# Rows of negated maxima made from PSUM, and two pairs of score banks instead of three, in a two-layer attention kernel

### What is the reference?

```python
def _L0_xattn_ref(value, key, query, mask, ...):      # value = key = ctx, query = x
    v, k, q = (heads(value) @ wv, heads(key) @ wk, heads(query) @ wq)
    scores = jnp.einsum('bqhd,bkhd->bhqk', q, k)
    scores = jnp.where(mask == 0, jnp.float32(-1e+20), scores)
    attn = jax.nn.softmax(scores / jnp.sqrt(jnp.float32(EMBED)), axis=-1)
    out = jnp.einsum('bhqk,bkhd->bqhd', attn, v).reshape(B, S, E)
    x = layernorm(out @ w_out + b_out + query, g1, beta1)
    ff = jax.nn.relu(x @ w_ff1 + b_ff1) @ w_ff2 + b_ff2
    return layernorm(ff + x, g2, beta2)

def _L1_xattn_ref(x, encoder_outputs, tgt_mask, ...):
    h = _layernorm(x, ln1_g, ln1_b)
    x = x + _mha(h, h, h, ..., tgt_mask)                            # layer 1
    h = _layernorm(x, ln2_g, ln2_b)
    x = x + _mha(h, encoder_outputs, encoder_outputs, ..., None)    # layer 2
    h = _layernorm(x, ln3_g, ln3_b)
    return x + jax.nn.relu(h @ ff_w1 + ff_b1) @ ff_w2 + ff_b2
```

### Which lines change?

There are four parts.

1. The reduction to maxima negates, `m_tok` itself is turned (8 rows instead of 16), and the split in high and low is done after the turn: ScalarE rounds the 8 rows into `nmT[:, s, 0]`, VectorE subtracts that from the rows in PSUM into `nmT[:, s, 1]`. Two DMAs send them, one for each part. `nmT` loses its index of the half (`hs`) and takes the part in its place. In layer 1 one step "ng" stays, which adds `nan_col`.
2. Two pairs of banks and four single ones, instead of three and two.
3. At the start the mask is loaded first on ScalarE's queue, all three raw copies of ctx are started by SyncE, and most of GpSimd's loads are planned behind the first query product.
4. A new `BONUS`: other lists of steps on every engine.

```diff
-BANK_PAIRS, BANK_ONES = 3, 2
+BANK_PAIRS, BANK_ONES = 2, 4
...
-BONUS = {('window', 'tensor'): 0.1, ('window', 'vector'): 0,
...
+BONUS = {('window', 'tensor'): 0, ('window', 'vector'): 0,
...
+        if n not in ("mask1", "xT1", "kraw1", "sides"):
+            first = first + [(T, ("qp", 0, 0, 0))]
         p.add(G, ("load", n, 0), "load", first, kb=kb, own=2 * COST[G, "load"] if n == "kraw1" else 0.0)
...
-                p.add(V, ("ng", l, s, hs), "ng", [(V, ("mx", l, s, hs, t, sp)) for t in range(TT) for sp in range(2)])
-                p.add(T, step, "nm", [(V, ("ng", l, s, hs))], takes=("one", step))
-                p.add(A, step, "nm", [(T, step)], gives=[("one", step)])
-                p.add(Y, step, "dma", [(A, step)], kb=NM_KB)
+                found = [(V, ("mx", l, s, hs, t, sp)) for t in range(TT) for sp in range(2)]
+                if l == 1:
+                    p.add(V, ("ng", l, s, hs), "ng", found)
+                p.add(T, step, "nm", [(V, ("ng", l, s, hs))] if l == 1 else found, takes=("one", step))
+                p.add(A, step, "nm", [(T, step), (Y, ("nm", l, s, 0) if hs else ("nm", l - 1, s, 1))][:2 if l or hs else 1])
+                p.add(V, step, "nm", [(A, step)], gives=[("one", step)])
+                p.add(Y, step, "dma", [(V, step, 0.45)], kb=NM_KB, own=0.55)
...
-        nm_tok = sb("nm_tok", [P, LANES, 2, TT, 16])
-        nmT = sb("nmT", [16, LANES, 2, S], F32R)
+        nmT = sb("nmT", [8, LANES, 2, S], F32R)
...
-                for r in (0, 1):
+                for r in range(R_ROWS):
                     sp.dma_start(*raw_pairs(r, 0, 1)).then_inc(landed["kraw0_first"], 16)
                 sp.wait_ge(raw_cleared, 2)
-                for r in (0, 1):
+                for r in range(R_ROWS):
                     sp.dma_start(*raw_pairs(r, 1, PAIRS)).then_inc(landed["kraw0"], 16)
...
-                        sp.dma_start(q_stack[R_ROWS + PARTS * R_MAX::PARTS * LOW_ROW, s, 4 * hs:4 * hs + 4].bitcast(F32),
-                                     nmT[:, s, hs].bitcast(F32)).then_inc(max_rows[s][hs], 16)
+                        for low in range(2):
+                            if not past("sp", evac(step).sem, evac_count(step, 1 - low)):
+                                sp.wait_ge(evac(step).sem, evac_count(step, 1 - low))
+                            first = R_ROWS + PARTS * R_MAX + PARTS * LOW_ROW * low
+                            sp.dma_start(q_stack[first::HROWS, s, 4 * hs:4 * hs + 4].bitcast(F32),
+                                         nmT[:, s, low].bitcast(F32)).then_inc(max_rows[s][hs], 16)
...
+                act.dma_start(mask0_raw, dram["mask0"].partition_broadcast(MAX_ROWS)).then_inc(landed["mask0"], 16)
+                act.dma_start(xT(0), dram["xT"][0].rearrange("p f t -> p (f t)")).then_inc(landed["xT0"], 16)
                 act.dma_start(col[:], dram["cols"]).then_inc(landed["cols"], 16)
-                act.dma_start(xT(0), dram["xT"][0].rearrange("p f t -> p (f t)")).then_inc(landed["xT0"], 16)
-                act.dma_start(mask0_raw, dram["mask0"].partition_broadcast(MAX_ROWS)).then_inc(landed["mask0"], 16)
-
-                act.wait_ge(raw_cleared, 1)
-                act.dma_start(*raw_pairs(2, 0, 1)).then_inc(landed["kraw0_first"], 16)
-                act.wait_ge(raw_cleared, 2)
-                act.dma_start(*raw_pairs(2, 1, PAIRS)).then_inc(landed["kraw0"], 16)
...
-                        nc.scalar.activation(nmT[:, s, step[3]], d.rearrange("p a q -> p (a q)")[0:16, 0:S], ACT.Copy
-                                             ).then_inc(ev, 2)
+                        before, sent = max_rows[s][1 - step[3]], 32 * (l + step[3])
+                        if not past("act", before, sent):
+                            act.wait_ge(before, sent)
+                        nc.scalar.activation(nmT[:, s, 0], d.rearrange("p a q -> p (a q)")[0:8, 0:S], ACT.Copy
+                                             ).then_inc(ev, 1)
...
-                        nc.vector.tensor_reduce(found, pair_ps[:, UNIT["pair", step]], AX.X, ALU.max
+                        nc.vector.tensor_reduce(found, pair_ps[:, UNIT["pair", step]], AX.X, ALU.max, negate=True
                                                 ).then_inc(taken(step).sem, 1)
...
-                        if l == 1:
-                            for t in range(TT):
-                                ins = nc.vector.tensor_scalar(high[:, t].bitcast(F32R), found[:, t], -1.0, nan_col[:, t:t + 1],
-                                                              ALU.mult, ALU.add)
-                        else:
-                            ins = nc.vector.tensor_scalar(high.bitcast(F32R), found, -1.0, None, ALU.mult)
-                        ins.then_inc(neg_hi.sem, 1)
-                        dve.wait_ge(neg_hi.sem, neg_hi.after(step))
-                        last = nc.vector.scalar_tensor_tensor(low, found, -1.0, high, ALU.mult, ALU.subtract)
-                        last.then_inc(neg_lo.sem, 1)
+                        for t in range(TT):
+                            found = m_tok[:, s, hs, t]
+                            ins = nc.vector.tensor_scalar(found, found, nan_col[:, t:t + 1], None, ALU.add)
+                        ins.then_inc(nan_added.sem, 1)
+                    elif kind == "nm":
+
+                        if not past("dve", ev, evac_count(step, 1)):
+                            dve.wait_ge(ev, evac_count(step, 1))
+                        nc.vector.tensor_tensor(nmT[:, s, 1], d.rearrange("p a q -> p (a q)")[0:8, 0:S], nmT[:, s, 0].bitcast(F32),
+                                                ALU.subtract).then_inc(ev, 1)
...
-                            mm = nc.tensor.transpose(dd[0:16, P * t:P * t + P], nm_tok[:, s, step[3], t], ident)
+                            mm = nc.tensor.transpose(dd[0:8, P * t:P * t + P], m_tok[:, s, step[3], t], ident)
```

More of the change, by code:

```diff
@@ L106 @@
            "ff2_0": 1024, "ff2_1": 1024, "qkv1": 768, "qkv2": 768, "wo": 512}
[L107 to L110, removed]
+WIRE_FREE_AT = 8.0
+FREE_AT = {"tensor": 5.5, "vector": 7.2, "scalar": 5.4, "gpsimd": 5.0, "sync": 5.4}
+LANDS = {**{("tensor", ("qp", 0, 0, c)): 5.5 for c in range(PAIRS)},
+         **{("scalar", ("kt", 0, 0, c)): 8.3 if c else 7.2 for c in range(PAIRS)}}
 ADD_ON = {(s, c): "gpsimd" if s or c else "vector" for s in range(LANES) for c in range(PAIRS)}
@@ new lines @@
```

(56 more changed lines are left out.)

1 line of the change is left out of this document (removed), and 2 rows, old and new, of the table COST.

### What did one profiled run look like?

How to read it: one execution, slowest core, us unless ns; L and a number is a source line. 1 busy time by engine, 2 the same in 40 slices (tenths; PEclk the granted TensorE clock), 3 DMA queues, 4 the chain that set the end, 5 groups by cost and what they waited for, 6 DMA issues and landing times.

```text
span 218.0 us, 3915 instructions; the slowest of 8 cores (213.4 to 218.0 us)
## 1 busy us (share of the span) xinstructions
PE 192.9 (88%) x1564; PEld 133.7 (61%) x1564; DVE 152.2 (70%) x291; ACT 101.1 (46%) x162; POOL 68.8 (32%) x91
## 2 busy tenths in 40 slices
PE   7664589889979999979999999998878999999994
PEld 3232234455469999947756667577434555889982
DVE  4769889976885156589979676779999868650101
ACT  2494237499954437211362635813117778151210
POOL 6399437107867485932000003003000004030000
PEclk9999599999999999999999999999999999999999
DMA  6783027032725423272630000324410000000011
GB/s 136 175 292 120 14 51 229 23 119 72 232 96 141 174 60 135 72 289 75 268 147 3 9 4 6 145 65 177 152 51 3 6 5 3 2 0 3 0 48 48
DMA packets 7538, 19.87 MB, mean 91 GB/s; under 512 B 1188, under 2 KB 1580, under 8 KB 7168
## 3 DMA queue, kind: packets, MB, share of 16 engines
q0 software_dynamic: 2592, 11.08, 15.9%
q1 hardware_dynamic: 4536, 8.00, 10.5%
q10 hardware_dynamic: 392, 0.55, 1.2%
HBM read 12.41 MB, written 0.52 MB: 59 GB/s over the span
## 4 chain that ended last, share of the span: by engine, by line
PE 56%; DVE 30%; ACT 5%; issue 3%; POOL 3%; DMA 2%; ACTq 0%; DVEq 0%; POOLq 0%
DVE m_tok L1082 13%; PE one_ps L1193 13%; PE one_ps L1347 12%; PE one_ps L1405 7%; PE pair_ps L1387 7%; PE one_ps L1329 5%; PE pair_ps L1382 5%; ACT probs L977 3%; DVE nm_tok L1104 2%; DMA hid<-in_mask 2%; PE one_ps L1284 2%; PE one_ps L1316 1%; DVE q_stack L1016 1%; DVE hT L1064 1%; PE pair_ps L1199 1%
## 5 line engine op out<-in xcount | busy, mean ns | idle before, releaser
L1082 DVE TENSOR_REDUCE m_tok<-pair_ps 128x4 f32<-128x1024 f32 x48 | 56.6, 1216 | 7.2 <-PE pair_ps L1387 7.1
L977 ACT ACTIVATE probs<-pair_ps 128x1024 f32<-128x1024 f32 x48 | 47.1, 1021 | 26.8 <-PE pair_ps L1387 26.4
L873 POOL TENSOR_TENSOR res<-y,row 128x256 f32<-128x256 f32 x12 | 8.5, 731 | 85.3 <-DVE y L1140 81.9
L1140 DVE TENSOR_TENSOR y<-one_ps,res 128x512 f32<-128x512 f32 x10 | 6.9, 692 | 33.3 <-issue 13.8
L1347 PE MATMUL one_ps<-ff_w,hid 128*128 128x256 f32 x128 | 29.3, 379 | 0.0
L1193 PE MATMUL one_ps<-hT,ff_w 128*128 128x256 f32 x192 | 26.5, 291 | 1.8 <-DVE pv_t L1114 1.2
L1193 PEld LDWEIGHTS one_ps<-hT,ff_w 128*128 128x128 f32 x192 | 24.2, 188 | 3.4 <-DVE hT L1064 1.6
L1387 PE MATMUL pair_ps<-k_stack,q_stack 64*128 64x256 f32 x192 | 23.4, 335 | 3.0 <-POOL k_stack L788 1.8
L1405 PE MATMUL one_ps<-probs,v_ones 128*32 128x256 f32 x384 | 25.3, 384 | 0.7 <-ACT probs L977 0.7
L961 ACT ACTIVATE hid<-one_ps,col 128x256 f32<-128x256 f32 x32 | 13.4, 471 | 26.9 <-PE one_ps L1193 25.4
L1347 PEld LDWEIGHTS one_ps<-ff_w,hid 128*128 128x128 f32 x128 | 23.7, 190 | 2.9
(11 more groups left out here) (115 smaller groups left out, 283.0 us busy)
## 6 DMA issues: line engine op xcount, KB each, us to landing
q_stack<-qT SPq DMA_DIRECT2D x12, 256.0 KB, 2.5
ff_w<-in_ff POOLq DMA_DIRECT2D x4, 512.0 KB, 5.5
ff_w<-in_ff POOLq DMA_DIRECT2D x2, 1024.0 KB, 5.1
ff_w<-in_qkv POOLq DMA_DIRECT2D x2, 768.0 KB, 5.5
k_stack<-kT SPq DMA_DIRECT2D x6, 256.0 KB, 2.6
k_stack<-ctxT SPq DMA_DIRECT2D x6, 256.0 KB, 2.7
row<-in_rows POOLq DMA_DIRECT2D x2, 512.0 KB, 5.9
probs<-in_ctxT POOLq DMA_DIRECT2D x3, 256.0 KB, 3.6
```

The lines of the kernel that those rows point to most:

```text
L977: nc.scalar.activation(probs[:, UNIT["probs", key], kt].rearrange("p n s -> p (n s)"), pair_ps[:, UNIT["pair", step]].rearrange("p h k s - ...
L1082: nc.vector.tensor_reduce(found, pair_ps[:, UNIT["pair", step]], AX.X, ALU.max).then_inc(taken(step).sem, 1)
```

### What were the times without the change?

| what | value |
|---|---|
| time, median of 3 runs | 219.66 us (217.95 to 221.74) |
| the profiled execution: time | 219.77 us |
| the profiled execution: span of the slowest core (core 3) | 218.0 us |
| spans of the eight cores | 213.4 to 218.0 us |
| TensorE matmuls, busy | 192.9 us (88%) |
| VectorE, busy | 152.2 us (70%) |
| ScalarE, busy | 101.1 us (46%) |
| GpSimd, busy | 68.8 us (32%) |
| the chain that ended last, by engine | PE 56%, DVE 30%, ACT 5% |
| reductions to maxima (L1082, 48 of them) | 56.6 us, 1216 ns each |

### Did it help?

Change in run time: +8.1%.

The changed kernel takes 238.0 us (median of 4 runs; the kernel before took 220.1 us beside it). The ratio is 1.081 with a 95% interval of 1.066 to 1.096: slower by 8%, about 18 us, where 4 us less were forecast. Medians are over all runs, ratios over those without the slower state, in which one die shows a lower granted clock: here one of the four, with 251.3 us.

What follows compares the result with a forecast made beforehand. The prediction took the path in the score stages to go through VectorE, with exponentials waiting for negated maxima. Its terms, -3 - 1 - 0.7 + 2 - 1.5 = -4.2 us, gave 215.5 us, range 210 to 221.5.

Steps and rivals of the forecast that it cites:

- the price of the banks: Score stages: two pairs of banks instead of three, counted with two DMA issues a row, cost 2 us more together.
- the right way to the other side: All three layers: maxima and exponentials hold one pair each, rounds wait for their reader, about 225 us; slower by over 2%: 0.15.
- The held-up VectorE operation: Layer 0: dropping the 4.24 us operation on low maxima saves about 4 us, GpSimd's additions give 1 back, leaving 3.
- The second held-up operation: The sister operation of 1.35 us at 32.62, also SBUF only, is dropped; its stall is worth 1 us.
- The mask's earlier load: At the start: takes off at most the 1.6 us that VectorE waited for the mask; counted as 0.7 us.
- The single banks: Four single banks give back part of the 3.1 us lost behind q_stack, say 1.5 us.
- The new rows and their two DMA issues: Later layers gain little, as a new VectorE step replaces the old; two DMA issues a row share the 2 us cost.

### Why was the prediction wrong?

**The main cause: two pairs of score banks instead of three.** With three pairs and two single banks again in the code of the change, and an order made for that, the kernel took 223.0 us instead of 238.0. With identical lists of steps on every engine, two pairs and four singles took 233.9 us, three pairs and two singles 226.7: 7.2 us from how the banks are dealt and nothing else. In that pair of runs TensorE's idle time ahead of the warm matmuls in score banks fell from 9.6 to 2.1 us on core 0; the spans of that core, near full clock in both (0.992 and 1.000), differ by 4.9 us (224.8 and 219.9). The slowest cores differ by more, with a lower granted clock beside it: the lowest of the eight cores was 0.949 to 0.956 in every run with two pairs and 0.970 to 0.990 with three. A score tile is read by one engine for about 1.0 us (an exponential) or 1.2 us (a reduction), and TensorE takes about 0.5 us to fill it. With three pairs TensorE can fill one while the maxima of one lane and the exponentials of the other are read. With two it stands in front of a pair that is being read, and what comes behind in its list stands, too, also products that need only a single bank.

The Trainium skill, in "Perfetto Trace Analysis", section "Optimizing Tensor Performance", advises rotating independent matmul groups through different PSUM banks so that reading one out overlaps the next group's matmuls. The 9.6 us of waiting that became 2.1 us with one more pair agree with it.

**The step that failed** was the price of the banks. The prediction put "two DMA issues a row instead of one, and two pairs instead of three" at 2 us, from the 6.2 us that TensorE's loads already waited for maxima ahead of a pair. Dealt alone, with identical lists, the banks were worth 7.2 us; with the old rows and an order made for two pairs, 6.5 us; in the code of the change, with an order made for each, 11 to 15 us. After the change the same wait was 13.7 us in 24 places instead of 6.2 us in 10. The sum also went by the maxima alone, although half of the 96 score tiles are read by ScalarE: loads waited another 4.1 us for the exponentials ahead of a pair. The prediction named the right way to the other side, each round waiting for its own reader, and gave it 225 us, with 0.15 for slower by over 2%; the kernel took 238. The gains failed beside it: with three pairs, where the price of the banks is gone, the -4.7 us of the two held-up operations and the mask should have shown, but the new rows and start took 223.0 us against 220.7, in an order of their own.

**Term by term.** *The held-up VectorE operation (-3 us)* was real, and gone after the change: the new step took at most 0.42 us on any core. But it was read from the slowest core alone. In the profiled execution of the kernel before, the operation on low maxima took 4.24 us on cores 3, 4, 5 and 7 (spans 216.3 to 218.0 us) and at most 0.18 us on cores 0, 1, 2 and 6 (213.4 to 214.9 us); the means, 217.0 and 214.3 us, lie 2.7 us apart, which fits the 3 us for the slowest core. Yet after the change the first block, in which it lies, ended no earlier than on the cores that were not held up: before, the second lane's last output addition in it began at 88.5 to 90.1 us on the four held-up cores and at 85.6 to 87.1 us on the others, after it at 85.3 to 92.6 us, on the two cores of highest granted clock (0.993 and 0.999) at 85.4 and 86.8 us. On the other cores, what took the gain there is not shown; the 1 us that the prediction gave back for GpSimd was not measured by itself. *The second held-up operation (-1 us)* took 1.23 to 1.36 us once on every core and is gone too, but this doesn't show at the end of the first block either. *The mask's earlier load (-0.7 us)* brought nothing: the mask's first use moved from 5.56 to 3.65 us on the profiled cores, but the first reduction of scores moved from 12.30 to 13.18 us; ScalarE there waited for the rows' transfer into the raw copies (until 10.83 us, before 9.92 us). Over the eight cores that reduction began at 11.6 to 13.4 us before and at 12.0 us or later after. *The single banks (-1.5 us)*: the wait behind q_stack ahead of warm matmuls in a single bank, 3.1 us, did go, but in the kernel after, TensorE's waits ahead of score pairs had grown by more. *The new rows and their two DMA issues*: layers 1 and 2 took 101.4 us with three pairs and the new rows, on a core with a granted clock of 0.984, and 99.3 us in the kernel before, on one at 1.000, so nothing was gained there.

**What the parts add up to.** With three pairs, the new rows, start and order cost 2.3 us (220.7 to 223.0). From there to the best two-pair order of the same code that was run it is another 10.9 us (233.9), 7.2 of them shown with identical lists; with the order that came with the change it is 4.1 us more (238.0). Taking out all warm matmuls ahead of score tiles left 238.1 us, with a granted clock of 0.88 to 0.92 instead of 0.96 to 1.00; what they cost at an equal clock is not shown.

**What stays open.** With the old rows, two pairs cost only 6.5 us (227.2 us). So two pairs and the new rows together cost more than each alone, 18 us against 6.5 and 2.3. VectorE's 8.1 us of waiting for ScalarE's copy inside the new row step, time in which it reduces no tile and frees no pair, could do that, but its size does not go with the loss: with the change in another order that wait was 2.9 us and the kernel still took 236.6 us, and with identical lists it was 4.3 us with two pairs and 4.6 us with three. The kernels also differ in their order, and the cause of the rest stays open.

### What carries over to other kernels?

A wait for a buffer that already shows in several places is a warning, and not a price: in the change, with two buffers of three left, ten such waits of 6.2 us became 24 of 13.7 us. Count the readers before taking one away: in this kernel two engines read tiles of the same ring at the same time, and the third tile was the writer's. Read a hold-up from all cores before pricing it: the slowest core's 4.24 us stood on four cores of eight. And to price a buffer count in a kernel whose order is planned from it, hold the lists of steps fixed and deal only the buffers anew: here the plan's own end said 0.7 us in favour of two pairs, and the measured times said 7.2 us in favour of three.

### What did the runs show of the hardware?

The hold-up of VectorE beside GpSimd goes one way or the other in the same program. The operation on low maxima, with two inputs in SBUF, took 0.18 us on four cores and 4.24 us on four others, although its neighbours stood at the same distance: on core 0 it began 0.50 us ahead of GpSimd's next addition (18.87 and 19.37 us) and was through at once, on core 3 it also began 0.50 us ahead (19.79 and 20.29 us), and ended at 24.03, after three additions of 1.27 us in a row. What tips it is not shown. The step that replaced it reads one operand from PSUM and one from SBUF and took 0.37 to 0.42 us on all eight cores, also where GpSimd was adding (on core 3 at 24.00 us, inside four additions from 19.62 to 24.57 us). The Trainium skill, in "SBUF — State Buffer", section "Who interferes with whom", says that a VectorE instruction with two SBUF inputs contends with a GpSimd instruction that reads SBUF, and that one with at most one SBUF input does not, outside the modes that use both ports; the long cases and the new step agree with it. But the operation that made the high parts in the kernel before, with its one large input in SBUF, also took 1.23 to 1.36 us once on every core, where its median is 0.17 us; the same section names such operations among those that can contend.

Without the 79 warm matmuls ahead of score tiles, the mean granted clock of the eight cores lay between 0.883 and 0.924 in the profiled execution and between 0.875 and 0.939 in the other runs, where the change with them had 0.964 to 0.999 (1.0 is 2.4 GHz, the lower level 1.2 GHz). They took 24.0 us of TensorE's time on a core at full clock, and the kernel took the same 238 us without them.
